# An eight-core transformer tower: block attention's O copied a slot later, deviations by Ln and Exp, tables made on the chip

## The chip, the cores and the metric

One Trainium2 chip, all 8 of its NeuronCores, one program on each. A sequence of the batch belongs to two cores. The time is the device time in microseconds of the slowest core. Each core has TensorE (PE, with PEld for its weight loads), VectorE (DVE), ScalarE (ACT), GpSimd (POOL) and SyncE (SP), which here only issues DMAs.

## The reference, cut to what matters

```python
def reference(x, ...):                       # x: token ids, 4 x 512
    h = tok_ref(x, Wq, Wk)                   # one-hot + positions, 4 layers of softmax(q k^T) @ enc, causal
    h = h + attn_ref(layernorm(h), ...)      # 16 heads of 32, 2 key heads, rope, causal softmax
    h = h + ffn_ref(layernorm(h), ...)       # a transformer block with experts, below
def ffn_ref(x, ...):
    h = rmsnorm(x, ln1); q, k, v = h @ wq, h @ wk, h @ wv
    q, k = rmsnorm(q), rmsnorm(k)            # over all heads, then rope, 16 heads of 128, 4 key heads
    o = softmax(mask(q k^T / sqrt(128))) @ v @ wo
    x1 = x + o
    t = rmsnorm(x1, ln2)                     # router: top 2 of 8 experts, by sigmoid + bias
    return x1 + sum_e combine_e * (silu(t @ wg_e) * (t @ wu_e)) @ wd_e
```

`layernorm` divides by sqrt(var + 1e-5), `rmsnorm` by sqrt(mean square + 1e-6).

## The kernel before, in words

Every core computes the token stage and the first attention for its whole sequence of 512 rows (4 tiles of 128), and then, in the block, keys and values for all rows but queries, attention output and experts only for its own 256 rows (2 tiles, called slots of rows, SLOTS = 2). Products are in fp32r with each operand split into an upper part (`_h`) and a rest (`_l`), three matmuls each (`product`, L67 to L72): so most values are copied twice, ACT writes `x_h`, then DVE or POOL writes `x_l = x - x_h`.

The program is five stages, each a block of its own in which every engine runs a list written out by hand: `token_stage` (L75), `attention_stage` (L404), `block_project` (L889), `block_attend` (L1220) and `experts` (L1490). All engines meet at the end of a stage, and SP issues the next stage's DMAs only then. Inside a stage the loops run over software-pipelined slots: in slot s each engine does its part of several units of work, s, s - 1, s - 3 and so on, in a fixed order, and semaphores tie the engines together.

**Start (token stage).** SP's queue (L147 to L157) issues in this order: the ids, a 128x512 table of column numbers (`iota`), tile 0 of the positions, the first layer's weights (`W_in[:, 0:1]`, 512 KB), then by `load_const` the identity, the causal mask and `share`, then tiles 1 to 3 of the positions, the weights of the other layers and the attention weights. PE waits for all three of `load_const` (`const_ready` at 48, L188). DVE's `encode(0)` (L345 to L350) makes tile 0 of H from ids, iota and positions. ACT copies the upper part of the layer's weights in one piece (L288), then `upper(0)` (L293), and then, in slot 0, the turned tile `ET_h` (L305). DVE takes the rest of the weights in one piece (L354), does `encode(1)`, and then `ET_l` (L369). `project(0)` on PE (L197) needs `ET_l` and the weights' rest.

**Deviations.** Where a norm needs 1/sqrt(v + eps), ACT takes Sqrt, and DVE the reciprocal. It happens in `Moments.deviate` (L801 to L805, at the ends of the token and the attention stage), in `block_project` at `factors` (L1062), once for each of 4 key tiles (L1075) and once for each of 2 query tiles (L1084), and at the end of `block_attend` (L1368).
**Block attention.** `block_attend` has 32 units (2 row tiles of 16 heads; the first tile has 256 keys, the second 512). In slot s:

- PE: score(s), turn(s - 3) (transposes of the probabilities, which wait for `PT_l` of unit s - 5), and in even slots from 6 on apply(f), the product with V for a pair of heads f = (s - 6)/2; then out(s - 8), the product with Wo (L1288 to L1331).
- ACT (L1334 to L1362): Exp of unit s, `PT_h` of unit s - 3, in even slots `O_h` of the pair that PE has applied in the same slot (`pair_at(s)`), in slots 4 to 11 a piece of Wo's upper part, in slot 14 two casts of the first expert's weights.
- DVE (L1373 to L1407): the masked scores of unit s (L1379), `PT_l` of unit s - 4 (L1384), the reciprocal of unit s - 1 (L1389), in even slots `O_l` of the pair (L1392, after `O_h`), in slots 5 to 12 a piece of Wo's rest (L1397), and in slots 15, 16 and 18 the router's and the first expert's rests.
- POOL scales the probabilities (L1286).

After the last slot ACT takes two sums of squares (L1366) and the Sqrt (L1368).

Of the kernel before, what the change touches and what calls it, by code (L numbers as in the profile page):

```python
# [43 lines left out]

class Stage:
# [29 lines left out]
def token_stage(nc, H, const, eps, eps_ok, load_const, weights, moments, first, tok_w, ids_dram, pos_dram, iota_dram):  # L75
# [8 lines left out]
    NR = 4  # L84

# [6 lines left out]
    ident, mask, const_ready = const  # L92

    with nc.cleanup_on_exit(), ExitStack() as ctx:
# [24 lines left out]
        in_ids, in_tabs, in_pos = m.sem("in_ids"), m.sem("in_tabs"), [m.sem(f"in_pos{j}") for j in range(QT)]  # L119
# [39 lines left out]
        @block.gpsimd  # L159
        def _(pool):  # L160
            def lower(n, level, j):
# [25 lines left out]
        def _(pe):  # L187
            pe.wait_ge(const_ready, 48)  # L188
# [8 lines left out]
            def project(u):  # L197
                l, j = place(u)
                if j == 0:
                    pe.wait_ge(*((w_lo[1], l) if l else (w_lo[0], 1)))  # L200
# [85 lines left out]
        def _(act):  # L286
            act.wait_ge(w_in[0], 16)
            act.copy(W_h[:, 0], W_in[:, 0]).then_inc(w_hi, 1)  # L288
# [5 lines left out]

            upper(0)

            def slot(s):
# [28 lines left out]
                if s + 1 < QT:  # L326
                    upper(s + 1)
# [7 lines left out]
            moments.deviate(act, eps[:, 0:1], eps_ok)  # L335

        @block.vector
        def _(dve):
            for i, e in enumerate((LN_EPS, RMS_EPS)):
                dve.memset(eps[:, i:i + 1], e).then_inc(eps_ok, 1)  # L340
            dve.wait_ge(in_ids, 16)
            dve.tensor_copy(ids_f[:], ids_i[:]).then_inc(ids_ok, 1)
            dve.wait_ge(ids_ok, 1)
            dve.wait_ge(in_tabs, 16)
# [1454 lines left out]
```

## Time and profile before

| what | value |
|---|---|
| time, median of 3 runs | 481.2 us (479.97 to 482.71) |
| the profiled execution, its own time | 478.19 us |
| its span (first to last instruction), cores | 471.3 to 475.6 us |
| busy, slowest core | PE 384.7, DVE 279.3, ACT 237.1, POOL 159.8 us |
| mean granted TensorE clock of the cores | 0.921 to 0.935 of full speed |

The rows of this document are of core 5, with a span of 475.6 us; times in rows are microseconds from its first instruction. On it the token stage runs from 0 to about 104, attention to 230, the block's projections to 300, block attention to 388, the experts to the end. In a timeline a row reads: start, duration, engine, line, operation, output<-inputs, shapes; in brackets the idle time of the engine just before it and what ended it. SPq rows are DMAs being issued, not moved.

### The profile page before, as it was taken

How to read it: one execution, taken by the hardware profiler on the slowest of the kernel's cores; microseconds unless marked ns; L12 is line 12 of the kernel's file. 1: busy time of each engine (PE TensorE's matmuls, PEld its weight loads, DVE VectorE, ACT ScalarE, POOL GpSimd, SP SyncE). 2: the span in 40 equal slices, each digit the busy share in tenths (PEclk: the TensorE clock that was granted, in tenths of full speed). 3: DMA queues.
4: the chain of work that ended last, by engine and by line, in shares of the span. 5: the costliest groups of instructions: out<-in, count | busy, mean ns of one | idle time of the engine just before them, and what ended most of it. 6: DMA issues, size and time to landing. Idle time of an engine off the chain costs nothing. (4 is left out here: it accounts for less than half of the span.)

```text
span 475.4 us, 7382 instructions; the slowest of 8 cores (471.3 to 475.6 us)
## 1 busy us (share of the span) xinstructions
PE 384.7 (81%) x2496; PEld 325.4 (68%) x2496; DVE 279.3 (59%) x668; ACT 237.1 (50%) x547; POOL 159.8 (34%) x128
## 2 busy tenths in 40 slices
PE   0699999767487789796299997677799959989995
PEld 0588988656375667674178785566688849879993
DVE  2655555634747778873555685677766444942432
ACT  2477775423657585964023444687455342463510
POOL 0365663001334243343003131232222100788750
PEclk9999999997568998998679999789999977999998
DMA  8910000009600000000440000493000029764001
GB/s 214 299 41 1 1 1 0 1 6 324 203 1 1 2 0 1 3 1 1 87 112 0 2 2 0 133 250 131 2 0 1 1 65 282 241 204 142 1 0 44
DMA packets 25061, 33.30 MB, mean 70 GB/s; under 512 B 4672, under 2 KB 15168, under 8 KB 24896
## 3 DMA queue, kind: packets, MB, share of 16 engines
q1 hardware_dynamic: 25024, 32.83, 23.3%
q8 instruction: 20, 0.33, 0.3%
q14 instruction: 17, 0.14, 0.1%
HBM read 32.30 MB, written 0.52 MB: 69 GB/s over the span
## 5 line engine op out<-in xcount | busy, mean ns | idle before, releaser
L757 DVE CUSTOM_DVE_ANT_0 at_Pr<-at_S_bank,all_mask 128x128 f32<-128x128 f32 (+3 forms) x64 | 30.7, 487 | 29.2 <-PE at_S_bank L609 29.0
L886 POOL TENSOR_TENSOR bw_W_l<-bw_W_in,bw_W_h 128x1024 fp32r<-128x1024 f32 x12 | 28.4, 2370 | 41.7 <-DVE bw_W_h L882 41.7
L1286 POOL TENSOR_SCALAR ba_Pr<-ba_Pr,ba_rden 128x256 f32<-128x256 f32 (+1 forms) x32 | 21.4, 670 | 57.5 <-DVE ba_rden L1389 57.5
L699 ACT ACTIVATE at_Pr<-at_Pr,at_least 128x128 f32<-128x128 f32 (+3 forms) x64 | 35.9, 562 | 8.8 <-DVE at_least L757 8.4
L165 POOL TENSOR_TENSOR tok_E_l<-all_H,tok_E_h 128x512 fp32r<-128x512 f32 x16 | 21.3, 1334 | 43.6 <-ACT tok_E_h L325 24.6
L1343 ACT ACTIVATE ba_Pr<-ba_Pr,ba_least 128x256 f32<-128x256 f32 (+1 forms) x32 | 19.7, 617 | 24.0 <-DVE ba_least L1379 23.8
L615 PE MATMUL at_T_bank<-all_ident,at_Pr 128*128 128x128 f32 x160 | 29.6, 286 | 1.9 <-ACT at_Pr L699 1.2
L1475 POOL TENSOR_TENSOR ew_W_l<-ew_W_in,ew_W_h 128x2048 fp32r<-128x2048 f32 x6 | 27.7, 4624 | 8.6 <-ACT ew_W_h L1465 8.6
L1480 POOL TENSOR_TENSOR ew_Wd_l<-ew_Wd_in,ew_Wd_h 128x1024 fp32r<-128x1024 f32 x7 | 17.4, 2488 | 31.0 <-ACT ew_Wd_h L1470 31.0
L70 PE MATMUL bp_bank<-bw_W_h,bp_XT_l 128*128 128x512 f32 x64 | 26.6, 415 | 0.6 <-DVE bp_XT_l L1147 0.6
L609 PE MATMUL at_S_bank<-at_K_s,at_Q_s 128*128 128x128 f32 (+3 forms) x64 | 25.3, 406 | 1.6 <-DVE at_least L757 1.4
L72 PE MATMUL bp_bank<-bw_W_h,bp_XT_h 128*128 128x512 f32 x64 | 25.7, 402 | 0.0
L71 PE MATMUL bp_bank<-bw_W_l,bp_XT_h 128*128 128x512 f32 x64 | 25.7, 401 | 0.0
L1301 PE MATMUL ba_T_bank<-all_ident,ba_Pr 128*128 128x128 f32 x96 | 16.7, 284 | 9.7 <-DVE ba_PT_l L1384 9.5
L615 PEld LDWEIGHTS at_T_bank<-all_ident,at_Pr 128*128 128x128 f32 x160 | 20.6, 145 | 5.3 <-ACT at_Pr L699 2.1
L996 POOL TENSOR_TENSOR bp_rs<-bp_q_raw,bp_sin 128x128 f32<-128x128 f32 x16 | 8.5, 559 | 44.9 <-DVE bp_q_raw L1175 42.7
L1602 ACT CAST ex_A_h<-ex_hidden 128x512 fp32r<-128x512 f32 x8 | 5.0, 620 | 37.2 <-PE ex_Y_bank L72 25.5
L70 PE MATMUL ex_G_bank<-ex_X_h,ew_W_l 128*128 128x256 f32 x64 | 19.9, 311 | 4.1 <-POOL ew_W_l L1475 2.7
L70 PE MATMUL ft_Q_bank<-tok_W_h,tok_ET_l 128*128 128x256 f32 x64 | 20.1, 314 | 3.3 <-issue 2.4
L1379 DVE CUSTOM_DVE_ANT_0 ba_Pr<-ba_S_bank,sm_mask 128x256 f32<-128x256 f32 (+1 forms) x32 | 17.7, 554 | 7.5 <-PE ba_S_bank L72 7.2
L553 POOL TENSOR_TENSOR at_rs<-at_raw,aw_sin 128x288 f32<-128x288 f32 x8 | 6.2, 798 | 45.8 <-DVE at_raw L735 45.8
L1301 PEld LDWEIGHTS ba_T_bank<-all_ident,ba_Pr 128*128 128x128 f32 x96 | 11.6, 144 | 14.4 <-issue 11.9
(270 smaller groups left out, 1357.9 us busy)
## 6 DMA issues: line engine op xcount, KB each, us to landing
bw_W_in<-in_blk_w SPq DMA_DIRECT2D x6, 1024.0 KB, 12.4
bw_W_in<-in_blk_wo SPq DMA_DIRECT2D x8, 512.0 KB, 10.0
ew_W_in<-in_wg SPq DMA_DIRECT2D x8, 512.0 KB, 7.9
ew_W_in<-in_wu SPq DMA_DIRECT2D x8, 512.0 KB, 9.0
ew_Wd_in<-in_wd SPq DMA_DIRECT2D x8, 512.0 KB, 9.8
tok_W_in<-in_tok_w SPq DMA_DIRECT2D x1, 1536.0 KB, 14.4
aw_W_in<-in_attn_w SPq DMA_DIRECT2D x1, 1280.0 KB, 17.3
bp_norm<-in_blk_norm SPq DMA_DIRECT2D x1, 1280.0 KB, 10.1
```

The source lines that it names most:

```text
L70: pe.matmul(out, a_l, b_h, start=start, stop=False)
L71: pe.matmul(out, a_h, b_l, start=False, stop=False)
L72: return pe.matmul(out, a_h, b_h, start=False, stop=stop)
L165: pool.tensor_tensor(E_l[level % 2][:, j], H[:, j], E_h[level % 2][:, j].bitcast(F32), ALU.subtract).then_inc(enc_lo, 1)
L609: pe.matmul(S_bank[w % 2][:, 0:n], Q_s[:, w % RING], K_s[:, h // G, 0:n], start=True, stop=True).then_inc(s_done, 1)
L615: mm = pe.transpose(T_bank[w % 2][:, bass.ts(k, P)], Pr[w % NP][:, bass.ts(k, P)], ident[:])
L699: act.activation(Pr[s % NP][:, 0:n], Pr[s % NP][:, 0:n], ACT.Exp, bias=least[:, one], scale=-1.0, accum_out=den[:, j % 2, h:h + 1])\
L757: dve.tensor_tensor_reduce(out=Pr[s % NP][:, 0:n], in0=S_bank[s % 2][:, 0:n], in1=mask[:, SEQ - n:SEQ], scale=-SCALE, scalar=-MASKED, op0= ...
L886: pool.tensor_tensor(self.piece(self.W_l, i), self.piece(self.W_in, i), self.piece(self.W_h, i).bitcast(F32), ALU.subtract).then_inc(self. ...
L1286: pool.tensor_scalar(Pr[w % NP][:, 0:n], Pr[w % NP][:, 0:n], rden[:, one], 1.0, ALU.mult, ALU.mult).then_inc(p_norm, 1)
L1301: mm = pe.transpose(T_bank[w % 2][:, bass.ts(k, P)], Pr[w % NP][:, bass.ts(k, P)], ident[:])
L1475: engine.tensor_tensor(lo[:], raw[:], hi[:].bitcast(F32), ALU.subtract).then_inc(self.lo, 1)
```

## The change

Three edits.

1. In `block_attend`, `O_h` (ACT) and `O_l` (DVE) of a pair are done one slot later (`pair_at(s - 1)`), and on ACT between the Exp and `PT_h`, instead of behind `PT_h`. PE's order is as before.
2. Every Sqrt and its reciprocal become Ln and then Exp with scale -0.5, both on ACT, each a small instruction that waits for the one before. ACT's tables are loaded by hand: one that holds Ln and Exp at the start, Silu's ahead of expert 0, the first again ahead of the router's Exp, Silu's again ahead of expert 1.
3. iota, identity and mask are no longer loaded. POOL makes two tables of numbers by iota, DVE makes identity and mask from the second by a comparison each. SP's queue has only the ids and the positions first, then the other layers' weights, `share` and the attention's; the first layer's weights are issued by ACT's queue. PE waits for the identity alone. The first layer's weights are split in halves, behind `ET_h` on ACT and behind `ET_l` on DVE, and `encode(1)` comes behind them in slot 0; `upper(j)` is in slot j. `block_project` waits for `share` itself.

```diff
 @@ token_stage
             sp.dma_start(ids_i[:], ids_dram).then_inc(in_ids, 16)
-            sp.dma_start(iota[:], iota_dram).then_inc(in_tabs, 16)
             sp.dma_start(H[:, 0], pos_dram[0:P]).then_inc(in_pos[0], 16)
-            sp.dma_start(W_in[:, 0:1], w_view[:, 0:1]).then_inc(w_in[0], 16)
-            load_const(sp)
             for j in range(1, QT):
                 sp.dma_start(H[:, j], pos_dram[bass.ts(j, P)]).then_inc(in_pos[j], 16)
             sp.dma_start(W_in[:, 1:], w_view[:, 1:]).then_inc(w_in[1], 16)
+            load_share(sp)
             weights.load(sp)
...
         def _(pool):
+            pool.iota(iota[:], [[1, D]], base=0, channel_multiplier=0, allow_small_or_imprecise_dtypes=True).then_inc(counted, 1)
+            pool.iota(ahead[:], [[1, P]], base=0, channel_multiplier=-1, allow_small_or_imprecise_dtypes=True).then_inc(counted, 1)
...
-            pe.wait_ge(const_ready, 48)
+            pe.wait_ge(ident_ok, 1)
...
                 for t in range(DT):
+                    if u == 0 and t % HALF == 0:
+                        pe.wait_ge(w_lo[0], t // HALF + 1)
...
         def _(act):
-            act.wait_ge(w_in[0], 16)
-            act.copy(W_h[:, 0], W_in[:, 0]).then_inc(w_hi, 1)
+            act.dma_start(W_in[:, 0:1], tok_w.rearrange("l (t p) n -> p l t n", p=P)[:, 0:1]).then_inc(w_in[0], 16)
+            act.preload_act_table_set(LN_AND_EXP)
...
-            upper(0)
...
                     act.copy(ET_h[:].rearrange("p t n -> p (t n)"), X_bank[:]).then_inc(x_hi, 1)
+                if s == 0:
+                    act.wait_ge(w_in[0], 16)
+                    for i in range(2):
+                        act.copy(W_h[:, 0, bass.ts(i, HALF)], W_in[:, 0, bass.ts(i, HALF)]).then_inc(w_hi, 1)
...
+                if s < QT:
+                    upper(s)
...
-                if s + 1 < QT:
-                    upper(s + 1)
...
         def _(dve):
             for i, e in enumerate((LN_EPS, RMS_EPS)):
                 dve.memset(eps[:, i:i + 1], e).then_inc(eps_ok, 1)
+            dve.memset(mask[:, 0:SEQ - P], 0.0).then_inc(mask_ok, 1)
+            dve.wait_ge(counted, 2)
+            dve.tensor_scalar(ident[:], ahead[:], 0.0, None, ALU.is_equal).then_inc(ident_ok, 1)
+            dve.tensor_scalar(mask[:, SEQ - P:], ahead[:], 0.0, MASKED, ALU.is_gt, ALU.mult).then_inc(mask_ok, 1)
...
             encode(0)
-            dve.wait_ge(w_hi, 1)
-            dve.tensor_tensor(W_l[:, 0], W_in[:, 0], W_h[:, 0].bitcast(F32), ALU.subtract).then_inc(w_lo[0], 1)
-            encode(1)
...
+                if s == 0:
+                    for i in range(2):
+                        t = bass.ts(i, HALF)
+                        dve.wait_ge(w_hi, i + 1)
+                        dve.tensor_tensor(W_l[:, 0, t], W_in[:, 0, t], W_h[:, 0, t].bitcast(F32), ALU.subtract).then_inc(w_lo[0], 1)
...
-                if s + 2 < QT:
-                    encode(s + 2)
+                if s + 1 < QT:
+                    encode(s + 1)
 @@ Moments, called by both first stages in place of deviate
-    def deviate(self, act, eps, eps_ok):
+    def invert(self, act, eps, eps_ok):
...
-        act.activation(self.std[:], self.mv[:, :, 1], ACT.Sqrt, bias=eps).then_inc(self.std_ok, 1)
+        act.activation(self.log[:], self.mv[:, :, 1], ACT.Ln, bias=eps).then_inc(self.log_ok, 1)
+        act.wait_ge(self.log_ok, 1)
+        act.activation(self.rstd[:], self.log[:], ACT.Exp, scale=-0.5).then_inc(self.rstd_ok, 1)
 @@ attention_stage
-            dve.wait_ge(moments.std_ok, 1)
-            dve.reciprocal(rstd[:], moments.std[:]).then_inc(rstd_ok, 1)
-            dve.wait_ge(rstd_ok, 1)
+            dve.wait_ge(moments.rstd_ok, 1)
 @@ block_project: the same at factors and kv
-                    act.activation(qstd[:, one], ssqs[:, one], ACT.Sqrt, bias=eps[:, 1:2], scale=few[:, n, OF_QUERIES:OF_QUERIES + 1]).then_inc(q_std, 1)
+                    act.activation(qlog[:, one], ssqs[:, one], ACT.Ln, bias=eps[:, 1:2], scale=few[:, n, OF_QUERIES:OF_QUERIES + 1]).then_inc(q_log, 1)
+                    act.wait_ge(q_log, n + 1)
+                    act.activation(qroot[:, one], qlog[:, one], ACT.Exp, scale=-0.5).then_inc(q_root, 1)
...
+            dve.wait_ge(share_in, 16)
...
-                    dve.wait_ge(q_std, n + 1)
-                    dve.reciprocal(qinv[:, one], qstd[:, one]).then_inc(q_inv, 1)
-                    dve.wait_ge(q_inv, 2 * n + 1)
-                    dve.tensor_tensor(qinv[:, one], qinv[:, one], few[:, n, FACTOR:FACTOR + 1], ALU.mult).then_inc(q_inv, 1)
+                    dve.wait_ge(q_root, n + 1)
+                    dve.tensor_tensor(qinv[:, one], qroot[:, one], few[:, n, FACTOR:FACTOR + 1], ALU.mult).then_inc(q_inv, 1)
 @@ block_attend, ACT
+                if (f := pair_at(s - 1)) is not None:
+                    act.wait_ge(pv_done, f + 1)
+                    act.wait_ge(wo_done, max(PAIR * (f - PAIRS + 1), 0))
+                    act.copy(O_h[f % PAIRS][:], O_bank[f % PAIRS][:, 0:PAIR * P]).then_inc(o_hi, 1)
                 if 0 <= s - TURN < U:
                     w = s - TURN
                     act.wait_ge(pt_done, w + 1)
                     act.wait_ge(pv_done, max(w // PAIR - PAIRS + 1, 0))
                     act.copy(turned(PT_h, w), blocks(T_bank[w % 2], w)).then_inc(pt_hi, 1)
-                if (f := pair_at(s)) is not None:
-                    act.wait_ge(pv_done, f + 1)
-                    act.wait_ge(wo_done, max(PAIR * (f - PAIRS + 1), 0))
-                    act.copy(O_h[f % PAIRS][:], O_bank[f % PAIRS][:, 0:PAIR * P]).then_inc(o_hi, 1)
...
-            act.activation(ew.std[:], ew.ssx[:], ACT.Sqrt, bias=eps[:, 1:2], scale=1.0 / D).then_inc(ew.std_ok, 1)
+            act.activation(ew.log[:], ew.ssx[:], ACT.Ln, bias=eps[:, 1:2], scale=1.0 / D).then_inc(ew.log_ok, 1)
+            act.wait_ge(ew.log_ok, 1)
+            act.activation(ew.rstd[:], ew.log[:], ACT.Exp, scale=-0.5).then_inc(ew.rstd_ok, 1)
 @@ block_attend, DVE, at its old place in the slot
-                if (f := pair_at(s)) is not None:
+                if (f := pair_at(s - 1)) is not None:
 @@ experts
             for e in range(E):
+                if e < 2:
+                    act.preload_act_table(ACT.Silu)
...
                 if e == 0:
+                    act.preload_act_table_set(LN_AND_EXP)
                     act.wait_ge(l_done, 1)
...
-            dve.wait_ge(ew.std_ok, 1)
-            dve.reciprocal(rstd[:], ew.std[:]).then_inc(inverted, 1)
-            dve.wait_ge(inverted, 1)
+            dve.wait_ge(ew.rstd_ok, 1)
```

## Rows read from the trace of the kernel before

**Rows 1.** Busy time by stretch: us, each engine's busy us (instructions), PEclk, DMA, GB/s.

```profile
302.00:341.00 39.00, 30.55 (x163) 26.14 (x163) 30.09 (x90) 27.93 (x71) 11.73 (x18) 0.85 0.56 156
341.00:386.00 45.00, 43.31 (x266) 37.19 (x264) 25.24 (x69) 22.34 (x54) 9.69 (x14) 0.99 0.00 1
```

**Rows 2.** Timeline of the start of the token stage.

```profile
2.10 0.43 SPq L152 DMA_DIRECT2D tok_W_in<-in_tok_w  x1
...
6.08 0.75 DVE L349 SCALAR_TENSOR_TENSOR all_H<-tok_iota,tok_ids_f,all_H 128x512 f32<-128x512 f32 x1 [3.51 <-DMA all_H<-in_pos]
...
9.33 1.04 ACT L288 CAST tok_W_h<-tok_W_in 128x1024 fp32r<-128x1024 f32 x1 [7.31 <-DMA tok_W_in<-in_tok_w]
...
10.39 1.12 PE L194 MATMUL tok_X_bank<-all_ident,all_H 128*128 128x128 f32 x4 [10.39 <-DMA all_share<-in_share]
10.40 1.23 DVE L354 TENSOR_TENSOR tok_W_l<-tok_W_in,tok_W_h 128x1024 fp32r<-128x1024 f32 x1 [3.58 <-ACT tok_W_h L288]
...
11.55 0.59 ACT L305 CAST tok_ET_h<-tok_X_bank 128x512 fp32r<-128x512 f32 x1 [0.65 <-PE tok_X_bank L194]
...
13.22 0.68 DVE L369 TENSOR_TENSOR tok_ET_l<-tok_X_bank,tok_ET_h 128x512 fp32r<-128x512 f32 x1
...
14.00 0.55 PE L70 MATMUL ft_Q_bank<-tok_W_h,tok_ET_l 128*128 128x256 f32 x1 [2.49 <-issue]
```

**Rows 3.** Timeline, POOL: its first 128x512 operation of the token stage.

```profile
11.04 1.71 POOL L165 TENSOR_TENSOR tok_E_l<-all_H,tok_E_h 128x512 fp32r<-128x512 f32 x1 [10.60 <-ACT tok_E_h L293]
```

**Rows 4.** Timeline, ACT: table loads and what stands beside them.

```profile
103.93 0.30 ACT L805 ACTIVATE mt_std<-mt_mv,all_eps 128x4 f32<-128x4 f32 x1 [4.64 <-DVE mt_mv L799]
...
117.87 1.28 ACT L699 ACT_TABLE_LOAD   x1
119.16 0.40 ACT L699 ACTIVATE at_Pr<-at_Pr,at_least 128x128 f32<-128x128 f32 x1
...
302.12 0.51 ACT L1343 ACTIVATE ba_Pr<-ba_Pr,ba_least 128x256 f32<-128x256 f32 x1 [0.28 <-DVE ba_least L1379]
...
386.29 1.28 ACT L1368 ACT_TABLE_LOAD   x1
387.58 0.29 ACT L1368 ACTIVATE ew_std<-ew_ssx,all_eps 128x2 f32<-128x2 f32 x1
```

**Rows 5.** Timeline of the block's projections, reciprocal and Sqrt of a query tile.

```profile
254.57 0.39 ACT L1084 ACTIVATE bp_qstd<-bp_ssqs,all_eps,bp_few 128x1 f32<-128x1 f32 x1 [0.82 <-DVE bp_ssqs L1166]
...
254.99 0.17 DVE L1168 RECIPROCAL bp_qinv<-bp_qstd 128x1 f32<-128x1 f32 x1 [0.46 <-ACT bp_qstd L1084]
```

**Rows 6.** Timeline of block attention, slots 6 to 8 of DVE, first row tile.

```profile
308.36 0.42 DVE L1379 CUSTOM_DVE_ANT_0 ba_Pr<-ba_S_bank,sm_mask 128x256 f32<-128x256 f32 x1
...
309.58 0.37 ACT L1353 CAST ba_O_h<-ba_O_bank 128x256 fp32r<-128x256 f32 x1
...
309.98 0.42 DVE L1392 TENSOR_TENSOR ba_O_l<-ba_O_bank,ba_O_h 128x256 fp32r<-128x256 f32 x1 [0.79 <-ACT ba_O_h L1353]
...
311.45 0.42 DVE L1379 CUSTOM_DVE_ANT_0 ba_Pr<-ba_S_bank,sm_mask 128x256 f32<-128x256 f32 x1
...
312.36 0.66 PE L1301 MATMUL ba_T_bank<-all_ident,ba_Pr 128*128 128x128 f32 x2 [2.33 <-DVE ba_PT_l L1384]
```

**Rows 7.** Busy time of a stretch of block attention, columns as in rows 1.

```profile
314.00:318.00 4.00, 4.00 (x15) 3.42 (x15) 3.20 (x9) 2.97 (x9) 1.12 (x2) 0.50 0.92 282
```

**Rows 8.** Timeline, first expert's casts on ACT, first row tile's last slots.

```profile
329.00 1.91 ACT L1465 CAST ew_W_h<-ew_W_in 128x2048 fp32r<-128x2048 f32 x1
...
330.81 1.05 ACT L1470 CAST ew_Wd_h<-ew_Wd_in 128x1024 fp32r<-128x1024 f32 x1
```

**Rows 9.** Timeline of block attention, second row tile.

```profile
350.28 0.42 DVE L1392 TENSOR_TENSOR ba_O_l<-ba_O_bank,ba_O_h 128x256 fp32r<-128x256 f32 x1 [0.95 <-ACT ba_O_h L1353]
...
351.94 0.73 ACT L1343 ACTIVATE ba_Pr<-ba_Pr,ba_least 128x512 f32<-128x512 f32 x1 [1.69 <-DVE ba_least L1379]
...
354.71 0.40 PE L70 MATMUL ba_Y_bank<-bw_W_h,ba_O_l 128*128 128x512 f32 x1
```

More of the change, by code:

```diff
@@ L72, in product, with token_stage @@
     return pe.matmul(out, a_h, b_h, start=False, stop=stop)
-def token_stage(nc, H, const, eps, eps_ok, load_const, weights, moments, first, tok_w, ids_dram, pos_dram, iota_dram):
+def token_stage(nc, H, const, eps, eps_ok, load_share, weights, moments, first, tok_w, ids_dram, pos_dram):
     SCALE = float(TOK_DQK) ** -0.5
@@ L91, in token_stage @@
     CENTRE, TURN_FIRST, PROJECT_FIRST = U - 1, U, U + 1
-    ident, mask, const_ready = const
+    ident, mask, ident_ok, mask_ok = const
     with nc.cleanup_on_exit(), ExitStack() as ctx:
@@ L117, in token_stage @@
         O_bank = [m.bank(f"O_bank{i}") for i in range(2)]
-        in_ids, in_tabs, in_pos = m.sem("in_ids"), m.sem("in_tabs"), [m.sem(f"in_pos{j}") for j in range(QT)]
+        ahead = m.sb("ahead", [P, P])
+        in_ids, counted, in_pos = m.sem("in_ids"), m.sem("counted"), [m.sem(f"in_pos{j}") for j in range(QT)]
         w_in, w_hi, w_lo = [m.sem(f"w_in{i}") for i in range(2)], m.sem("w_hi"), [m.sem("w_lo_first"), m.sem("w_lo")]
@@ L198, in project @@
                 l, j = place(u)
-                if j == 0:
-                    pe.wait_ge(*((w_lo[1], l) if l else (w_lo[0], 1)))
+                if j == 0 and l:
+                    pe.wait_ge(w_lo[1], l)
                 pe.wait_ge(x_lo, u + 1)
@@ L417, in attention_stage @@
     SCALE = DH ** -0.5
-    ident, mask, const_ready = const
+    ident, mask, _, _ = const
     TURN, APPLY = 3, 5
@@ L886, in lower, with block_project @@
         pool.tensor_tensor(self.piece(self.W_l, i), self.piece(self.W_in, i), self.piece(self.W_h, i).bitcast(F32), ALU.subtract).then_inc(self.lo, 1)
-def block_project(nc, H, const, eps, moments, blk, own, ln1_dram, norm_dram, cos_dram, sin_dram, cosq_dram, sinq_dram, share, masks):
+def block_project(nc, H, const, eps, moments, blk, own, ln1_dram, norm_dram, cos_dram, sin_dram, cosq_dram, sinq_dram, share, share_in, masks):
     HQ, HKV, DH, RD = B_HQ, B_HKV, B_DH, B_RD
@@ L1061, in _ @@
                     act.wait_ge(squared, 2)
-                    act.activation(xstd[:], ratio[:], ACT.Sqrt, bias=eps[:, 1:2]).then_inc(xstd_ok, 1)
+                    act.activation(xlog[:], ratio[:], ACT.Ln, bias=eps[:, 1:2]).then_inc(x_log, 1)
+                    act.wait_ge(x_log, 1)
+                    act.activation(xinv[:], xlog[:], ACT.Exp, scale=-0.5).then_inc(x_inv, 1)
                     act.wait_ge(x_ok, SLOTS)
@@ L1074, in _ @@
                     act.wait_ge(k_sum, n + 1)
-                    act.activation(kstd[:, one], ssk[:, one], ACT.Sqrt, bias=eps[:, 1:2], scale=few[:, SLOTS + n, OF_KEYS:OF_KEYS + 1]).then_inc(k_std, 1)
+                    act.activation(klog[:, one], ssk[:, one], ACT.Ln, bias=eps[:, 1:2], scale=few[:, SLOTS + n, OF_KEYS:OF_KEYS + 1]).then_inc(k_log, 1)
+                    act.wait_ge(k_log, n + 1)
+                    act.activation(kroot[:, one], klog[:, one], ACT.Exp, scale=-0.5).then_inc(k_root, 1)
                     act.wait_ge(v_done, n + 1)
@@ L1696, in bass_lm_tower, with load_share @@
             weights = AttentionWeights(nc, attn_ctx, attn_w, attn_wo, attn_b, cos32, sin32)
-            def load_const(sp):
-                for to, dram in ((ident, ident_d), (mask, mask_d), (share, share_d)):
-                    sp.dma_start(to[:], dram).then_inc(const_ready, 16)
-            token_stage(nc, H, const, eps, eps_ok, load_const, weights, token_moments, first, tok_w, ids, pos, iota)
+            def load_share(sp):
+                sp.dma_start(share[:], share_d).then_inc(share_in, 16)
+            token_stage(nc, H, const, eps, eps_ok, load_share, weights, token_moments, first, tok_w, ids, pos)
             blk_ctx = ctx.enter_context(ExitStack())
@@ L1707, in bass_lm_tower @@
         masks = SlotMasks(nc, blk_ctx, (mask0_d, mask1_d))
-        block_project(nc, H, const, eps, moments, blk, own, ln1, blk_norm, cos64, sin64, cos_own, sin_own, share, masks)
+        block_project(nc, H, const, eps, moments, blk, own, ln1, blk_norm, cos64, sin64, cos_own, sin_own, share, share_in, masks)
         ew = ExpertWeights(nc, ctx, wg, wu, wd, ln2, router, rbias, before)
```

73 lines of the change are left out of this document (36 added, 37 removed).

## The prediction

> **What bounds the kernel now.** I read the page for the stages, then the busy time by stretch, then the timeline wherever the change touches something, because the five stages follow one another with a meeting of all engines between them: a microsecond saved inside a stage moves everything behind it, the next stage's DMAs included, unless something else in that stage is late instead. So each edit is priced in its own stage.
>
> At the start nothing runs on PE before 10.39 us, when it has `share`, the last of three constants, and its first real product starts at 14.00 [rows 2]. What ends last there is a chain on DVE: the weights' rest at 10.40, an `encode` for tile 1, then `ET_l` at 13.22. In block attention two halves differ. In the first (39 us) PE is busy for 30.55 us and DVE, with 30.09, has as much; in the second (45 us) PE is busy for 43.31 and DVE for 25.24 [rows 1]. The first half is where O's place in the slot can count; in the second PE sets the time. Table loads of ACT take 1.28 us, and matter only where a value already waits for ACT.
>
> **Tables made on the chip.** Before, SP issues the first weights at 2.10 and they are there at 9.33, 7.2 us later, behind two transfers of 256 KB; tile 0 of the positions is there by 6.08 [rows 2]. After, ACT issues the weights about when it wakes, near 0.8, beside tile 0 from SP. Bounds for their landing: no later than 0.8 + 7.2 = 8.0, as less lies ahead of them than before; no earlier than about 6.0, when before the first 512 KB of tables had landed. I take 7.5, near the late end, as tiles 1 to 3 of the positions now interleave. For tile 0 I take 5.6, with 6.5 as the late end. POOL's two tables: the trace has no iota. Bounds: almost nothing below, and 1.71 us each above, the slow 128x512 operation with two inputs [rows 3]; at 1.71 they are done by 4.2, and DVE's comparisons before 5.6, so they are costed at nothing, hidden behind tile 0. If an iota took over 2.4 us each it would show.
>
> Then the chain with durations of rows 2: `encode(0)` 0.75, to 6.35; four transposes 1.12, to 7.5; `ET_h` 0.59, to 8.1, by when the weights are there; first half of the weights' upper part, half of 1.04, to 8.7; `ET_l` 0.68 beside it; first half of the rest, half of 1.23, to 9.4; PE starts `project(0)` at about 9.6 and has 1.3 us of work before it needs the second half, which is there at 10.1. That is 14.00 - 9.6 = 4.4 us earlier. Bounds 3.0 (tile 0 and the weights late, POOL's lower parts slowing DVE) and 5.3 (landing at 6.0, the copies still to be done). Behind it, `encode(1)` has to be done only when `project(0)` is, 2.9 us later; it is. The other layers' and the attention's weights are issued earlier than before, with 576 KB less ahead of them, so they are not late for a consumer that comes 4.4 us earlier. **-4.4**.
>
> **Ln and Exp.** Five loads go: those at 117.87 and 386.29, and three more. The load before the token stage's Sqrt is over long before ACT's wait of 4.64 us ends, and it is the same at the attention's end; at block attention's start Exp waits for DVE's `least`, not for its load [rows 4]: these three are worth nothing. At 117.87 DVE has had four units of scores ready for ACT, and Exp follows at 119.16: **-1.3** (bounds: -1.3, and -0.6 if the pipeline makes up half of it in its fill). At 386.29 every engine waits for the Sqrt: -1.28. The experts' loads stay at their places.
>
> What it adds is an Exp on a handful of columns in each chain, at 0.30 us for the Sqrt of the same size plus 0.03 of handing over [rows 4], and it takes a reciprocal of 0.17 + 0.03 from DVE [rows 5]. Token end +0.33, less 0.2 at the start of attention: +0.1. Attention end **+0.3**. The projections: `factors` +0.1, two query tiles +0.12 each; the key tiles' DVE work has slack. Together +0.35 at most; I take **+0.35**, with nothing as the low bound. Block attention's end -1.28 + 0.33 = **-0.95**; the reciprocal that goes behind it is beside the expert weights' transfer.
>
> The Trainium skill, "ScalarE: Activation LUTs", section "What ACT_TABLE_LOAD costs", adds to the load a drain of about 1.38 us for every switch. The trace speaks against its being felt here: Exp starts at 119.16, at the very end of the load at 117.87 [rows 4]. By the page the sum would have two loads of 2.66 us in place of 1.28, 2.8 us more gain; see the rivals.
>
> **O a slot later.** In an even slot of the first half DVE masks, subtracts, inverts, and then stands for 0.79 us until `O_h` is there, whose cast (309.58) stands behind Exp and `PT_h`; mask to mask takes 311.45 - 308.36 = 3.09 us [rows 6]. After, `O_h` follows Exp at once in the next slot, so it comes about 0.3 us earlier against DVE's mask (the duration of `PT_h`, whose output DVE only needs a slot later). Between slots 5 and 12, where DVE also has a piece of Wo and is never free, that is 4 pairs by 0.3 = 1.2 us. In slot 14 ACT casts the first expert's weights, 1.91 and 1.05 us [rows 8]; `O_h` stood ahead of them and now stands behind them and slot 15's Exp. DVE then waits for `O_h` in slot 15 where it waited for `PT_h` in slot 16: I count +0.4. Against that, DVE's `PT_l` of the odd slot, for which PE stood idle 2.33 us at 312.36 [rows 6], comes a microsecond earlier against PE, and PE was at half clock, 1.2 GHz, in the stretch behind that gap (0.50) [rows 7]. With the gap near 1 us part of such stretches may run at 2.4 GHz: -0.7. Sum **-1.5**; bounds: 0 (the pipeline gives it back in slot 14), and -4 (both half-clock stretches go). In the second half PE has no gap, and O's margin is this: `O_l` of 350.28 is used at 354.71, 4.0 us after its end; one slot later it comes after the Exp of 351.94, so 352.7 + 0.4 + 0.4, near 353.4, and 1.3 us are left [rows 9]. Costed at nothing.
>
> **Sum.** -4.4 - 1.3 + 0.1 + 0.3 + 0.35 - 1.5 - 0.95 = -7.4 us. The profiled execution took 478.19 us (a span of 475.6 on this core, 2.6 around it), 0.6% below the median of the runs, 481.2. I put the difference on the median: 473.8. Against its own time it would be 470.8.
>
> **Rivals.**
> - *O's place gives nothing or all comes back in slot 14.* For it: PE is the bound a few slots later. Against it: DVE's wait is there in each pair. -5.9: 475.3. Chance 0.17.
> - *The clock comes back.* The gaps of over 2 us in block attention's first half go, and with them the stretches at 1.2 GHz behind them; the whole -4 is had, with the start's best end, -5.3: -10.8 in all, 470.4. Chance 0.13.
> - *The start is still tied to transfers.* If the weights land where they do now, at 9.33, and tile 0 later than now, the rest's first half ends at 10.5 at best and PE starts between 10.6 and 12; -2.5 instead of -4.4: 475.7. For it: tiles 1 to 3 and the other layers' weights now follow closely on SP's queue. Against it: fewer bytes in all. Chance 0.12. By the Trainium skill, "DMA: Bandwidth & Descriptors", section "Issuing engines are not separate DMA queues", transfers of all issuers interleave on the same engines and a second issuer saves issue time only; that is this rival's ground.
> - *A load costs twice what its row has.* By the page above: -10.2: 471.0. Chance 0.02, since the rows leave no room for it.
> - *Slower: O too late for PE in the second half.* If the 1.3 us of margin are not there, because `O_h` waits behind Exp and DVE does `O_l` behind `PT_l` and the next mask, PE stands in each of 8 pairs. It decides from a delay of 1.3 us per pair; at 1.5 us of idle each, and half clock in as long a stretch behind each, losing another 0.75, it is +18, less the 5.9 of the rest: 493. For it: PE has nothing else to do then, its order being fixed. Against it: the durations above. Chance 0.03.
> - *It does less than it says:* a table load put back by the program, or an iota on POOL slower than 2.4 us. Up to +3 on the forecast, 476.8. Chance 0.03.
>
> **How the numbers follow.** The forecast has the remaining 0.50: 473.8. The range takes in the rivals with a gain: low 468.0, the clock's case and 0.6% of scatter around the median; high 478.0, the late start with O's worth nothing (-4.0) and the same scatter. A measurement tells 0.5%, 2.4 us, from no change. All cases but the slower one and a pile of small failures lie below that: faster 0.92, same 0.05, slower 0.03.
>
> **What would show it.** PE's first product at 9.6 us and its first transposes at 6.4; ACT's first weight copy behind `ET_h`; four table loads in all, and Exp in attention straight behind DVE's first `least`; two small ACT rows 0.3 us apart wherever there was a Sqrt; the stretch from Sqrt to the first expert DMA shorter by a microsecond; DVE's idle time ahead of `O_l` near 0.45 us in the first half, and PE's longest gaps there below 2 us. The forecast is wrong if PE's first product is behind 11, if block attention takes as long as before, or if PE shows idle time ahead of its Wo products in the second half.

## The result and the profile after

The changed kernel takes 475.0 us (median of 4 runs, 473.49 to 476.35), the kernel before 480.9 on the same chips: a ratio of 0.987, 95% interval 0.983 to 0.991, 5.9 us less. Forecast were 473.8 us and 7.4 less. The profiled execution took 473.49 us. In some executions of several of these kernels the cores of one die run at a lower granted clock and the time is several per cent longer; medians and ratios in this document leave these out.

The stages show where it went. Each ends where SyncE issues the next one's first transfers; the token stage is counted from TensorE's first product. Medians of the 8 cores of one profile, in us, worked out from the timelines:

| stage | before | after | difference | forecast |
|---|---|---|---|---|
| PE's first product starts | 13.98 | 11.96 (9.99 to 12.75) | -2.0 | -4.4 |
| token stage | 91.10 | 92.21 | +1.1 | about +0.3 (an Exp at its end) |
| attention | 124.89 | 122.46 | -2.4 | -1.2 (load, Exp at its end) |
| block's projections | 69.93 | 69.78 | -0.15 | +0.35 |
| block attention | 86.31 | 83.34 (cores 7, 6, 2: 84.5, 86.3, 86.9) | -3.0 | -2.45 |
| experts | 86.86 | 86.86 | 0 | 0 |

So the sum was off by 1.5 us, and its first term alone by 2.4: too much gain at the start, 0.8 us too little cost in the token stage, and too little gain in attention (by 1.2) and in block attention (by 0.5). The core that ends last, core 2, is one of the two that gained nothing in block attention; its token stage (93.8 us) and its projections (71.2) are long as well, and core 6, the other of the two, is among the first to end (span and mean granted clock by core):

```profile
core 2: 471.7 us, clock 0.930
...
core 6: 464.7 us, clock 0.930
```

**The start.** Timelines of core 4, against [rows 2]: the two issues (ACT's queue for the weights, SP's for tile 0), then DVE, ACT and PE:

```profile
0.73 0.47 ACTq L294 DMA_DIRECT2D tok_W_in<-in_tok_w  x1
1.17 0.42 SPq L155 DMA_DIRECT2D all_H<-in_pos  x1
...
8.61 0.75 DVE L361 SCALAR_TENSOR_TENSOR all_H<-tok_iota,tok_ids_f,all_H 128x512 f32<-128x512 f32 x1 [5.21 <-DMA all_H<-in_pos]
11.21 0.69 DVE L378 TENSOR_TENSOR tok_ET_l<-tok_X_bank,tok_ET_h 128x512 fp32r<-128x512 f32 x1 [1.84 <-ACT tok_ET_h L310]
11.81 1.28 DVE L384 TENSOR_TENSOR tok_W_l<-tok_W_in,tok_W_h 128x512 fp32r<-128x512 f32 x2
...
9.46 1.09 PE L199 MATMUL tok_X_bank<-all_ident,all_H 128*128 128x128 f32 x4 [9.46 <-DVE all_H L361]
12.64 0.55 PE L73 MATMUL ft_Q_bank<-tok_W_h,tok_ET_l 128*128 128x256 f32 x1 [2.09 <-DVE tok_W_l L384]
...
11.07 1.14 ACT L314 CAST tok_W_h<-tok_W_in 128x512 fp32r<-128x512 f32 x2
```

The bracket of DVE's first row says that DVE waits 5.21 us, for tile 0 of the positions; ACT's cast of the weights has no bracket, so it waits for nothing. The chain behind tile 0, `encode` to product, takes 4.03 us on all 8 cores (forecast: 4.0); but the encode starts at 5.96 to 8.72, where 5.6 was forecast. The order of the two transfers came out the other way round from the forecast: by the semaphores' times the weights, issued 0.44 us earlier, land at 4.75 to 7.96 us, and tile 0 lands 0.6 to 1.3 us behind them on every core. The tables cost nothing: both iotas and DVE's comparisons are over by 2 us.

**Ln and Exp.** ACT's timeline of core 2 at the token stage's end and in the experts, against [rows 4]: two small rows 0.33 us apart, and with one load at 1.23 (not shown) and one at 405.00 there are four table loads.

```profile
103.47 0.30 ACT L817 ACTIVATE mt_log<-mt_mv,all_eps 128x4 f32<-128x4 f32 x1 [5.94 <-DVE mt_mv L811]
103.80 0.21 ACT L819 ACTIVATE mt_rstd<-mt_log 128x4 f32<-128x4 f32 x1
...
388.93 1.28 ACT L1617 ACT_TABLE_LOAD   x1
...
399.82 1.28 ACT L1625 ACT_TABLE_LOAD   x1
```

**Block attention.** ACT's and DVE's timelines of core 0, slots 13 to 15; the rows that answer to [rows 6] and [rows 8]:

```profile
320.17 0.51 ACT L1359 ACTIVATE ba_Pr<-ba_Pr,ba_least 128x256 f32<-128x256 f32 x1 [1.01 <-DVE ba_least L1397]
320.68 0.35 ACT L1364 CAST ba_O_h<-ba_O_bank 128x256 fp32r<-128x256 f32 x1
320.93 0.37 ACT L1369 CAST ba_PT_h<-ba_T_bank 128x256 fp32r<-128x256 f32 x1
...
322.62 1.91 ACT L1484 CAST ew_W_h<-ew_W_in 128x2048 fp32r<-128x2048 f32 x1
324.44 1.04 ACT L1489 CAST ew_Wd_h<-ew_Wd_in 128x1024 fp32r<-128x1024 f32 x1
```

```profile
321.06 0.42 DVE L1410 TENSOR_TENSOR ba_O_l<-ba_O_bank,ba_O_h 128x256 fp32r<-128x256 f32 x1 [0.52 <-ACT ba_O_h L1364]
...
326.27 0.42 DVE L1410 TENSOR_TENSOR ba_O_l<-ba_O_bank,ba_O_h 128x256 fp32r<-128x256 f32 x1 [2.46 <-ACT ba_O_h L1364]
```

`O_h` now stands between Exp and `PT_h`, and DVE's wait ahead of `O_l` is 0.52 us in slots 7 to 13, where it was 0.79 in slots 8 to 12. At 326.27 it is 2.46: slot 15's `O_h` is behind the experts' casts. On core 2 the same casts wait for their data, and `O_h` and DVE's `O_l` wait behind them:

```profile
328.19 1.90 ACT L1484 CAST ew_W_h<-ew_W_in 128x2048 fp32r<-128x2048 f32 x1 [2.11 <-DMA ew_Wd_in<-in_wd]
330.00 1.04 ACT L1489 CAST ew_Wd_h<-ew_Wd_in 128x1024 fp32r<-128x1024 f32 x1
330.94 0.50 ACT L1359 ACTIVATE ba_Pr<-ba_Pr,ba_least 128x256 f32<-128x256 f32 x1
...
331.44 0.35 ACT L1364 CAST ba_O_h<-ba_O_bank 128x256 fp32r<-128x256 f32 x1
```

```profile
331.83 0.43 DVE L1410 TENSOR_TENSOR ba_O_l<-ba_O_bank,ba_O_h 128x256 fp32r<-128x256 f32 x1 [4.67 <-ACT ba_O_h L1364]
```

```profile
324.00:328.00 4.00, 4.00 (x25) 3.48 (x26) 2.01 (x9) 1.52 (x7) 1.43 (x3) 1.00 0.32 108
328.00:332.00 4.00, 0.83 (x8) 0.62 (x6) 0.17 (x1) 3.81 (x6) 0.00 (x0) 0.88 0.00 0
332.00:336.00 4.00, 3.60 (x10) 2.85 (x11) 3.97 (x9) 1.14 (x4) 2.31 (x1) 0.50 0.00 0
```

In the last fence (core 2, busy time by stretch, columns as in [rows 1]) PE works 0.83 of 4 us behind the late transfer, and then at a granted clock of 0.50, which is 1.2 GHz. With a wait of 2.1 us of ACT this core's stage is 3.5 us longer than core 0's; on cores 6 and 7 the wait is 2.06 and 0.77 us, and the stage 2.9 and 1.1 us longer.

### The profile page after: what moved, and what is told of

The parts are those of the page before. It is cut to its first block and busy times, and to the rows that moved or that the text cites. A ratio compares the mean times of both kernels' runs of the same rounds, so it can differ in the third digit from the quotient of the medians.

```text
span 471.7 us, 7382 instructions; the slowest of 8 cores (464.6 to 471.7 us)
## 1 busy us (share of the span) xinstructions
PE 384.9 (82%) x2496; PEld 325.8 (69%) x2496; DVE 278.3 (59%) x663; ACT 232.9 (49%) x553; POOL 163.8 (35%) x130
## 5 line engine op out<-in xcount | busy, mean ns | idle before, releaser
L1302 POOL TENSOR_SCALAR ba_Pr<-ba_Pr,ba_rden 128x256 f32<-128x256 f32 (+1 forms) x32 | 25.3, 790 | 55.9 <-DVE ba_rden L1407 55.9
L378 DVE TENSOR_TENSOR tok_ET_l<-tok_X_bank,tok_ET_h 128x512 fp32r<-128x512 f32 x17 | 11.8, 691 | 13.6 <-ACT tok_ET_h L310 13.6
```

The source lines that it names most:

```text
L1302: pool.tensor_scalar(Pr[w % NP][:, 0:n], Pr[w % NP][:, 0:n], rden[:, one], 1.0, ALU.mult, ALU.mult).then_inc(p_norm, 1)
```

## The experiments

**1. One edit at a time.** Three kernels have one edit of the change each, and one has all but the first edit.

```diff
-                if (f := pair_at(s)) is not None:
+                if (f := pair_at(s - 1)) is not None:
```

This, for `O_h` (moved ahead of `PT_h`) and `O_l`, is all of `o_alone`; `o_back` is the changed kernel with it undone. `ln_alone` is the kernel before with the change's second edit, `tables_alone` with its third.

> The kernel before with one edit of the change, O_h and O_l a slot later. Theory A (O's move is worth a stall in each pair of heads): block attention falls from 86.3 to about 83.3 us in the median of the cores, DVE's intervals from mask to mask in the first half go from 3.1 and 1.9 to 2.8 and 1.9 us, and the cores on which the first expert's weights land late keep about 86; the other stages stay within 0.5 us. Time 478 to 480 against 481. Theory B (O's move gives nothing of its own, the shorter stage of the changed kernel was the clock or the other edits): block attention stays at 86 in the median, time 481.

> The kernel before with Ln and Exp from one table set and the table loads written by hand, nothing else. Theory A (attention's first Exp loses its load, and TensorE its fall to half clock behind it): attention stage 124.9 to 122.5 us, token stage +0.2 (Ln and a small Exp in the place of one Sqrt), projections within 0.3, time 478.5 to 479.5. Theory B (the load's own 1.28 us and no more): attention stage 123.6, time 479.8 to 480.3.

> The kernel before with the tables made on the chip, its transfers left out, W_in's first layer issued by ScalarE, and the start's casts reordered, nothing else. Theory A (the start gains 2 us as in the changed kernel and the reordered casts give back 1 in the token stage): PE's first product at 12 us, token stage 92.0, the other stages unchanged, time 479.5 to 480.5. Theory B (the token stage's loss came from Ln and Exp at its end): token stage 91.2, time 478.5 to 479.2.

> The changed kernel with O_h and O_l at their old slot. Theory A (the cores on which the expert's weights land late gain nothing from O's move, and one of them ends last): block attention 86.3 in the median instead of 83.3, but the slowest core about as before, time 475.5 to 477. Theory B (the move is worth its median gain to the time as well): 478.

Measured, with 95% intervals of the ratio and the medians of the cores of one profile each:

| kernel | us | ratio | first product | token | attention | projections | block attention |
|---|---|---|---|---|---|---|---|
| before | 481.0 | 1 | 13.98 | 91.10 | 124.89 | 69.93 | 86.31 |
| o_alone | 478.4 | 0.995 (0.993 to 0.998) | 14.34 | 91.11 | 124.98 | 70.06 | 84.40 |
| ln_alone | 477.1 | 0.993 (0.991 to 0.995) | 14.72 | 92.08 | 121.28 | 69.60 | 85.27 |
| tables_alone | 478.4 | 0.996 (0.994 to 0.999) | 12.66 | 92.01 | 123.53 | 69.78 | 86.40 |
| o_back | 477.5 | 0.993 (0.991 to 0.996) | 12.21 | 92.22 | 123.56 | 69.33 | 85.77 |

The parts add up: 0.47 + 0.70 + 0.36 = 1.5%, against 1.3% for the whole, within the intervals. The table's attention medians are less sure than they look: `tables_alone` changes nothing there and still reads 1.4 us less than the kernel before, because five of its cores, and only two of that kernel's, are at 123.5 us (the last section has these levels). For each edit:

*O* is worth 1.9 us in block attention in the median, 1.2 to 2.0 by core. Theory A had the place right and a size too large (it had taken the whole 3.0), and its late cores near 86 us did not come: no cast of the first expert's weights waits in this run. In the stages of the table nothing else moves in the median; the experts' stage, which is not in it, reads 88.0 us in this profile (86.2 to 89.6) against 86.9, and why was not looked into. PE's timeline, core 1 of `o_alone`, has the gap that was 2.33 us in [rows 6]:

```profile
310.41 0.41 PE L1301 MATMUL ba_T_bank<-all_ident,ba_Pr 128*128 128x128 f32 x2 [1.11 <-DVE ba_PT_l L1384]
313.24 0.41 PE L1301 MATMUL ba_T_bank<-all_ident,ba_Pr 128*128 128x128 f32 x2 [0.53 <-DVE ba_PT_l L1384]
```

From mask to mask DVE takes 1.9 and 2.8 us, 4.7 for a pair, where it was 3.1 and 1.9. On most cores the clock gave nothing: cores 1 and 2 keep 1.00 behind these gaps and take 84.37 and 84.38 us, cores 0 and 7 fall to 0.7 for a while and take 84.68 and 84.26; core 3 with 0.65 takes 85.1, but so does core 6 (85.0) with 1.00. One kind of core is the exception, and the core of [rows 6] and [rows 7] is of that kind. Core 5 of the kernel before takes 87.7 us for the stage, the other seven 86.3 or 86.4, and is at a low clock a second time, in the second row tile; it is shown here above core 0 of the same profile (the clock is the third number from the end):

```profile
340.00:344.00 4.00, 4.00 (x19) 3.30 (x18) 2.63 (x6) 1.29 (x3) 0.69 (x1) 0.71 0.00 0
```

```profile
340.00:344.00 4.00, 3.77 (x23) 3.02 (x22) 3.10 (x9) 2.63 (x7) 1.15 (x2) 1.00 0.00 0
```

In the four profiles with O at its old place 5 of 32 cores are like it, 1.2 to 1.7 us longer than the others of their profile; in the eight with O moved none of 64 is. That O's place decides it is likely by these counts, not shown. In `o_back` the slowest core of the profile is 475.5 us long with a block attention of 85.8, and 477.5 stands between the two theories' values; it doesn't tell them apart.

*Ln and Exp* are worth 1.05 us in block attention (its end), and in the attention stage the cores that end first go from 123.5 to 121.1: the 2.4 us of theory A. The median falls by 3.6 and the time, 477.1, is 1.4 below theory A's range, so part of this gain no theory had. The token stage costs 0.2 (91.3 against 91.1) on most of the cores with a quick `project(1)` (1.42 us from the start of its first product to that of its last); four of eight take 2.52 us for it, the pace of `project(0)`, and read 92.8 to 93.2 for the stage. Such cores are in every other profile, `o_alone`'s too, and none in the kernel before's.

*The tables* give 1.3 us at the start (2.0 in the whole change) and take 0.9 back in the token stage in the median, 0.6 to 0.9 on the cores with a quick `project(1)`. The stages are theory A's, so the token stage's loss belongs to this edit and not to the Exp; the time, 478.4, is at the low end of theory B's range and by itself would not have said so.

**2. The start.** Tile 0 shares the DMA engines with the weights that ACT issues 0.44 us ahead of it. `one_queue` gives them one after the other to SP, tile 0 first:

```diff
             sp.dma_start(H[:, 0], pos_dram[0:P]).then_inc(in_pos[0], 16)
+            sp.dma_start(W_in[:, 0:1], w_view[:, 0:1]).then_inc(w_in[0], 16)
...
-            act.dma_start(W_in[:, 0:1], tok_w.rearrange("l (t p) n -> p l t n", p=P)[:, 0:1]).then_inc(w_in[0], 16)
```

> The changed kernel with W_in's first layer issued by SyncE behind tile 0 of the positions, where ScalarE issued it on a queue of its own; nothing else. In the changed kernel PE's first product starts 4.03 us after DVE's first encode on all 8 cores, and the encode waits for tile 0, at 5.96 to 8.72 us. Theory A (tile 0 shares the DMA engines with W_in, issued at the same time on the other queue): with one queue the encode starts at 5.5 to 6.7 us on every core, as in the kernel before, and PE's first product at 10 to 11 us, bounded then by W_in's landing; time 1 to 2 us less than the changed kernel's. Theory B (tile 0 waits for the bytes of all the cores, whatever the queue): the encode stays at a median near 8 us and PE's first product near 12.

The time is 472.5 us (3 runs), ratio 0.984 (0.981 to 0.987), which overlaps the changed kernel's interval; the rows tell more. The encode starts at 4.80 to 6.11 us and PE's first product at 10.23 in the median (9.88 to 11.04), 1.7 earlier than in the changed kernel. Core 4 again, DVE's, ACT's and PE's rows:

```profile
4.80 0.75 DVE L361 SCALAR_TENSOR_TENSOR all_H<-tok_iota,tok_ids_f,all_H 128x512 f32<-128x512 f32 x1 [2.25 <-DMA all_H<-in_pos]
...
8.39 1.14 ACT L314 CAST tok_W_h<-tok_W_in 128x512 fp32r<-128x512 f32 x2 [1.03 <-DMA tok_W_in<-in_tok_w]
...
9.88 0.55 PE L73 MATMUL ft_Q_bank<-tok_W_h,tok_ET_l 128*128 128x256 f32 x1 [3.14 <-DVE tok_W_l L384]
```

Tile 0 is there 3.8 us earlier on this core, 2.2 in the median, and now the weights end last: ACT waits 1.03 us for them. With two queues they had been there before `ET_h` on every core, and it was tile 0 that was late. Theory B, in which the queue doesn't matter, is out. The edit puts tile 0 on one queue with the weights and also ahead of them; which of the two did it, no run separates. The Trainium skill's page "DMA: Bandwidth & Descriptors", section "Issuing engines are not separate DMA queues", says that DMAs of different issuers interleave on the same engines, and that a second issuer saves only the time to issue. The trace fits: what ACT's queue could save is an issue of 0.43 us [rows 2], and tile 0 came 3.8 us later for it on this core.

**3. The token stage.** `weights_first` has GpSimd split the second layer's weights before tile 3's embedding:

```diff
-            for j in range(QT):
+            for j in range(QT - 1):
                 lower(j + 1, 0, j)
+            own_weights(1)
+            lower(QT, 0, QT - 1)
...
-                if s % QT == 2 and s // QT + 1 < TOK_LAYERS:
+                if s > QT and s % QT == 2 and s // QT + 1 < TOK_LAYERS:
                     own_weights(s // QT + 1)
```

> The changed kernel with GpSimd splitting the second layer's W_in ahead of tile 3's embedding and not behind it. Theory A (the token stage's 0.9 us come from slot 5, where PE waits for tok_W_l behind a GpSimd order that now starts a slot later): the token stage falls from 92.0-92.2 to 91.3-91.6 on the cores that are not at low clock in the second projection. Theory B (they come from the first slot, where TensorE, ScalarE and DVE now carry three more steps): no change, 92.2.

The four cores with a quick `project(1)` take 91.31 to 91.62 us, where the changed kernel has 91.9 to 92.3; 0.6 of the 0.9 us is this order. The time, 474.7 us, is of a single run and tells nothing here. GpSimd's row of core 2, whose first product starts at 10.38, and under it that of the changed kernel's core 0, with 11.33:

```profile
21.77 2.39 POOL L174 TENSOR_TENSOR tok_W_l<-tok_W_in,tok_W_h 128x1024 fp32r<-128x1024 f32 x1
```

```profile
26.81 2.38 POOL L174 TENSOR_TENSOR tok_W_l<-tok_W_in,tok_W_h 128x1024 fp32r<-128x1024 f32 x1
```

and PE's wait for it, changed kernel, core 0:

```profile
29.24 0.39 PE L73 MATMUL ft_Q_bank<-tok_W_h,tok_ET_l 128*128 128x256 f32 x1 [0.36 <-POOL tok_W_l L174]
```

`upper(j)` had moved from slot j-1 to slot j, and with it GpSimd's whole order. The other 0.3 us are there before GpSimd's order matters: counted from PE's first product, the third tile's products start at 9.00 us in the kernel before (core 5), and at 9.27 both in the changed kernel and in `weights_first` (core 4 of each). Which of the start's new steps takes them was not separated.

**4. The experts' casts.** `casts_late` moves them behind `O_h`:

```diff
-                if s == EXPERT:
+                if s == EXPERT + 1:
                     ew.upper(act, 0)
                     ew.upper_down(act, 0)
...
-                if s == EXPERT + 2:
+                if s == EXPERT + 3:
                     ew.lower(dve, 0)
-                if s == EXPERT + 4:
+                if s == EXPERT + 5:
                     ew.lower_down(dve, 0)
```

> The changed kernel with ScalarE's two casts of the first expert's weights at slot 15, behind O_h, and not at slot 14, ahead of it; DVE's two subtractions one slot later too. Theory A (on cores 2, 6 and 7 of the changed kernel O_h and O_l stood behind a cast that waited 0.8 to 2.1 us for the weights, which cost those cores 1.1 to 3.5 us): no core's block attention above 84.0 us, and DVE's longest interval from mask to mask below 4.5 us where it was 6.2; time 0 to 2 us less than the changed kernel's. Theory B (late weights stall ScalarE wherever the casts stand): cores with 85 to 87 us are left.

Block attention takes 82.56 us in the median, 84.13 on the worst core, and slot 15's interval is 2.0 us (it was 4.0, and 6.2 on core 2); the longest is now 4.9 to 5.2, two slots later, behind the casts' new place, so theory A's 4.5 was wrong there. The ordinary cores gain 0.8. Core 6 of this run has its weights as late as core 2 of the changed kernel had them, 29.4 us into the stage:

```profile
326.73 0.35 ACT L1364 CAST ba_O_h<-ba_O_bank 128x256 fp32r<-128x256 f32 x1
...
327.47 1.91 ACT L1484 CAST ew_W_h<-ew_W_in 128x2048 fp32r<-128x2048 f32 x1
```

```profile
327.12 0.43 DVE L1410 TENSOR_TENSOR ba_O_l<-ba_O_bank,ba_O_h 128x256 fp32r<-128x256 f32 x1 [0.52 <-ACT ba_O_h L1364]
```

The cast waits 0.11 us, `O_l` 0.52 instead of 4.67, and the stage takes 83.4 us on this core. The worst core, 0, is not held by its weights, which land 4.0 us ahead of the cast; its intervals in slots 6 and 8 are 2.9 and 2.4 us where the others have 1.9. The time, 473.1 us (3 runs) with a ratio of 0.985 (0.982 to 0.988), isn't told apart from the changed kernel's.

**5. A load put back.** `load_again`:

```diff
                     act.wait_ge(rden_ok, max(j - 1, 0))
+                    if s == 0:
+                        act.preload_act_table_set(LN_AND_EXP)
```

> The changed kernel with one table load of the same set put back ahead of attention's first Exp, where the kernel before had its own. Theory A (the load leaves TensorE idle for 1.2 us at that place, it falls to half clock for the next 3 us, and so costs more than its 1.28): attention stage +1.8 to +2.1 us, from the level of 121.0 to 123.0, and PE's granted clock near 0.5 in the 3 us behind the load where it was 1.00. Theory B (1.28 and no more): 122.3 on the fastest cores.

The time is 476.2 us, ratio 0.990 (0.988 to 0.993). No core's attention is below 123.40 us, where the changed kernel's lowest was 120.95. ACT's rows of core 5, then PE's:

```profile
115.43 1.28 ACT L714 ACT_TABLE_LOAD   x1
116.72 0.40 ACT L715 ACTIVATE at_Pr<-at_Pr,at_least 128x128 f32<-128x128 f32 x1
```

```profile
117.27 0.48 PE L629 MATMUL at_T_bank<-all_ident,at_Pr 128*128 128x128 f32 x1 [1.49 <-ACT at_Pr L715]
117.54 1.06 PE L614 MATMUL at_X_bank<-all_ident,at_stack 128*128 128x128 f32 x4
```

and the stretches, `load_again` core 5, before core 5, changed kernel core 1 (PE's clock is the third number from the end):

```profile
118.00:121.00 3.00, 3.00 (x16) 2.63 (x14) 2.22 (x12) 2.11 (x10) 0.80 (x2) 0.56 1.00 304
```

```profile
121.00:124.00 3.00, 3.00 (x20) 2.13 (x19) 2.38 (x12) 2.58 (x11) 1.55 (x2) 0.53 0.99 334
```

```profile
118.00:121.00 3.00, 2.65 (x18) 2.05 (x16) 1.78 (x12) 2.65 (x12) 0.00 (x0) 1.00 0.99 296
121.00:124.00 3.00, 2.58 (x19) 1.50 (x18) 2.37 (x11) 2.56 (x12) 1.56 (x2) 1.00 1.00 321
```

The load takes 1.28 us and Exp follows at once. PE, idle for 1.49 us, then works 3 us near 1.2 GHz: four transposes take 1.06 us, where the changed kernel's core 1 takes 0.60. From ACT's first cast of the stack for one tile to its first for the next it is 14.7 us on six cores, without the load 12.65 to 12.75 on five. That is 2.0 us for a load of 1.28, as theory A has it; at the stage's end the lowest core is 2.45 higher, more than it expected. Three cores of the changed kernel take 13.4 there without a load. And the stage's end shows the load on the lowest cores only: the median is 123.50 us with it, and in the runs without it on the same chip 123.54 (`one_queue`), 123.87 (`casts_late`) and 121.21 (`weights_first`). On their cores near 123.8 the piece above takes 12.65 us too, and the clock is lower once more near 70 us into the stage. So 2.0 us is what the load costs in its place; what of it reaches the time is not shown.

**6. All three mends**, those of 2, 3 and 4 together, beside the changed kernel as it is.

> The changed kernel with the last three edits together: W_in's first layer on SyncE's queue behind tile 0, GpSimd's second W_in ahead of tile 3, ScalarE's expert casts behind O_h. Theory A (the three are independent, as their stages are): PE's first product at 10.2 us, token stage 91.5 us where its clock is up, block attention 82.5 us, so 1.7 + 0.6 + 0.8 us less than the changed kernel on an ordinary core and up to 3.5 more on one with late expert weights; time 3 to 4.5 us less than the changed kernel's on the same chip. Theory B (what is saved ahead is taken back in the attention stage, where the clock falls again and cores level off at 123.8 us): at most 1.5 us less.

> The changed kernel as it is, beside the one above on the same chip. It should show its first result again, a ratio to the kernel before of 0.987, with PE's first product at 12.0 us and block attention at 83.3 us in the median.

`all_three` takes 469.8 us, ratio to before 0.980 (0.976 to 0.983); the changed kernel 474.7, 0.988 (0.986 to 0.991). That is 4.9 us less than the change, a little more than theory A's 3 to 4.5, and 10.6 less than before. First product 9.74 against 11.36 us, block attention 82.62 against 84.18, the token stage 91.3 to 91.6 on the four cores with a quick `project(1)` (its median hardly moves, 92.2 against 92.3). Three cores have their expert weights only 28.7 to 29.0 us into the stage; their casts wait at most 0.14 us and the stage takes 82.7 to 83.0 us, where the changed kernel beside it, with its weights at 28.7 and 29.1 on two cores, takes 85.3 and 85.7. The attention stage, which no mend touches, went from 123.8 (seven cores of eight) to 121.1 (six); theory B had expected it to take the gain back. So part of the 4.9 may not be theirs; the stages of theory A make 1.6 + 0.6 + 1.6 = 3.8. The run of the changed kernel had its first products at 9.99 to 12.96 us, 0.6 less in the median than expected, and 0.9 more in block attention, with five cores whose casts wait 0.6 to 2.2 us.

## Why the prediction was right, and where its steps were wrong

The total was near (475.0 for 473.8, in the range, faster), and part of that is luck: several of its steps missed, to both sides.

- **The start, -4.4, measured -2.0.** The chain of 4.0 us and the hidden tables were right. What failed is "For tile 0 I take 5.6, with 6.5 as the late end": it was there at 6.0 to 8.7. I let the second queue delay the weights only, and not the tile beside them. By the prediction's own sign, a first product behind 11 us, this step is wrong: the median is 11.96. It was the rival "still tied to transfers" that came, near its time (10.6 to 12) and its price (-2.5), but with half of its mechanism: tile 0 was later than before, the weights weren't late. Experiment 2 shows that the issue of the weights on the other queue, ahead of tile 0, is the cause.
- **The token stage, priced at its end only.** That the other layers' weights "are not late for a consumer that comes 4.4 us earlier" looked at their transfer. The step not priced is what the new order of the casts does to the slots behind it: 0.9 us (experiment 1), of which 0.6 is `upper(j)` in a later slot with GpSimd's order behind it (experiment 3) and 0.3 is not told.
- **Attention's first Exp, -1.3, measured -2.0 in its place.** The term was mis-sized: the load's own time was taken, not the half clock that came behind PE's idle time (experiment 5). How much of it the stage as a whole keeps, its levels hide. The drain of 1.38 us that the Trainium skill ("ScalarE: Activation LUTs", "What ACT_TABLE_LOAD costs") adds to a switch isn't what is seen. In [rows 4], where the set does change, Exp starts 1.29 us after the load does, with ACT busy up to the load.
- **Projections, +0.35, measured -0.15** (-0.3 with the edit alone): covered, the low bound of nothing was the better value.
- **O, -1.5, measured -1.9.** 0.3 us a pair is what DVE's intervals show. The -0.7 for the clock didn't come on most cores, although PE's gap fell below 2 us as forecast and the clock stayed up on some; the rows it was read from are of the one core of eight that was at low clock longer (experiment 1). What came in its place: O's first turn is a slot later, so by slot 15 DVE is 2.0 us ahead, and not 1.2. The +0.4 at slot 14 was right in its place and near: DVE loses 0.5 there by slot 17, and 0.8 come back when the casts move. The last 0.4 us come behind the last mask (16.2 us from it to the stage's end, 16.6 before).
- **Block attention's end, -0.95, measured -1.05.**
- **Not seen at all:** ACT's casts for the first expert stand ahead of `O_h`, and wait for a transfer of 1.5 MB that was covered in the kernel before and is not on 3 cores of 8. It cost core 2, the slowest of the profile, its whole gain of this stage, and experiments 4 and 6 show that the casts' place is what makes a late transfer costly. Two things make it late. The faster first row tile reaches the casts 26.8 us into the stage and not 28.3. And the last of the three pieces lands later: at 24.8 to 26.9 us in the kernel before, at 24.5 to 29.6 in the changed one. Without the second the first costs nothing: `o_alone` reaches its casts as early and no core waits. Why the pieces land later was not found; two cores of `ln_alone` (28.3 and 28.8) and one of `o_back` (28.7) have it as well, with O at its old place.

## What to carry to other kernels

A second DMA queue did not bring two transfers sooner here, it put off the one needed first: issue what is needed first ahead of the rest, and look at which ends last afterwards. When a step moves by a slot, follow every engine that has its work in that step's order, and every cast that waits for a transfer which the faster code now reaches earlier: what is needed at once should not stand behind it. Price a wait that holds TensorE by what its clock does behind it, from a stretch at either level, and not by the wait alone. And read a stage on all cores before you price it from one.

## What the runs showed of the hardware

A hole of 1.2 to 1.5 us in PE's work, left by a table load, was followed by 3 us at a mean granted clock of 0.53 to 0.56, in two kernels. The attention stage has levels: without the load about 121.0, 122.5 and 123.8 us, with it about 123.5 and 125 and some cores near 126, often most cores of one profile at the same one, in kernels that don't differ there. On most cores of the higher levels the clock falls once more or twice more late in the stage; what decides it was not settled, and it is as large as two of the edits.
